# Attention of a fused two-layer transformer kernel: another order of PV, denominator and w2 matmuls, and a third w2 slice buffer

**Trace summary.** One profiled execution on the slowest core, in us unless ns is written; L12 is line 12 of the kernel. 1 busy time (PEld: TensorE's weight loads), 2 busy tenths in 40 slices (PEclk: granted clock), 3 DMA queues, 4 the chain that ended last, 5 costly groups with the idle time before them and its releaser, 6 DMA issues.

```text
span 3339.9 us, 47467 instructions; the slowest of 8 cores (3324.5 to 3339.9 us)
## 1 busy us (share of the span) xinstructions
PE 3070.9 (92%) x15319; PEld 1385.2 (41%) x15626; DVE 1523.4 (46%) x2431; ACT 1526.0 (46%) x2163; POOL 427.9 (13%) x553
## 2 busy tenths in 40 slices
PE   3588999999989999999999999999999999999996
PEld 1143444444444434344434343434343434444443
DVE  4443545454445443434343434343434342155657
ACT  3444454544445453534353535353535352155655
POOL 4030202021110202020202020202020200000000
PEclk8699999999999999999999999999999999999997
DMA  6789665757493938434333333333333327222222
GB/s 133 138 182 210 183 166 162 174 147 185 136 205 117 201 124 173 136 120 139 133 120 128 122 127 123 126 128 121 132 120 133 120 102 243 94 76 89 108 76 101
DMA packets 116350, 463.57 MB, mean 139 GB/s; under 512 B 12464, under 2 KB 20784, under 8 KB 108592
## 3 DMA queue, kind: packets, MB, share of 16 engines
q1 hardware_dynamic: 99744, 392.94, 36.2%
q0 software_dynamic: 12336, 52.90, 11.4%
q10 hardware_dynamic: 4032, 14.68, 1.5%
HBM read 470.43 MB, written 72.35 MB: 163 GB/s over the span
## 4 chain that ended last, share of the span: by engine, by line
PE 74%; DMA 8%; ACT 6%; issue 5%; DVE 4%; POOL 1%; another core or an unknown queue 0%; ACTq 0%; DVEq 0%; SPq 0%; POOLq 0%
PE ps L655 30%; PE ps L763 12%; PE ps L680 8%; PE ps L866 7%; PE ps L743 4%; DMA w1sl<-w1s 4%; PE ps L776 4%; PE ps L869 3%; PE ps L724 2%; ACT pT L1015 2%; DVE o_asm L1279 2%; DMA w1sl<-w 1%; DMA w2sl<-w 1%; ACT rl L1026 1%; ACT rl L1025 1%
## 5 line engine op out<-in xcount | busy, mean ns | idle before, releaser
L655 PE MATMUL ps<-h2n,w1sl 128*128 128x512 bf16 x5370 | 1234.4, 380 | 47.8 <-DMA w1sl<-w1s 15.3
L655 PEld LDWEIGHTS ps<-h2n,w1sl 128*128 128x128 bf16 x5504 | 530.8, 98 | 659.1 <-issue 54.2
L763 PE MATMUL ps<-ffn,w2sl 128*128 128x512 bf16 x2730 | 659.1, 381 | 19.6 <-DMA w2sl<-w 10.2
L1204 DVE SCALAR_TENSOR_TENSOR ffn<-ps,c_cols,gel 128x512 bf16<-128x512 f32 x336 | 252.2, 751 | 686.0 <-PE ps L655 509.7
L997 ACT ACTIVATE gel<-ps,c_cols 128x512 bf16<-128x512 f32 x336 | 230.7, 687 | 458.7 <-PE ps L655 456.6
L763 PEld LDWEIGHTS ps<-ffn,w2sl 128*128 128x128 bf16 x2816 | 262.3, 98 | 330.9 <-issue 59.4
L1015 ACT ACTIVATE pT<-ps,negm 128x1024 bf16<-128x1024 f32 (+3 forms) x312 | 325.8, 1078 | 95.2 <-PE ps L724 95.0
L583 POOL TENSOR_TENSOR t<-qc,tab 128x512 f32<-128x512 bf16 x128 | 163.2, 1275 | 852.5 <-ACT qc L928 666.9
L866 PE MATMUL ps<-xnT,W 128*128 128x512 bf16 x998 | 228.6, 379 | 2.6 <-DVE yh L1287 1.2
L1269 DVE TENSOR_TENSOR pT<-pT,c_mask_pf 128x512 bf16<-128x512 bf16 (+1 forms) x312 | 113.6, 364 | 251.2 <-ACT pT L1015 250.1
L925 ACT ACTIVATE sqb<-ps 128x512 bf16<-128x512 f32 x128 | 76.3, 596 | 287.4 <-PE ps L680 276.6
(11 more groups left out here) (134 smaller groups left out, 2921.3 us busy)
## 6 DMA issues: line engine op xcount, KB each, us to landing
w1sl<-w1s SPq DMA_DIRECT2D x330, 512.0 KB, 4.5
w2sl<-w2s SPq DMA_DIRECT2D x120, 704.0 KB, 4.3
W<-wqks SPq DMA_DIRECT2D x45, 1024.0 KB, 10.3
x<-x SPq DMA_DIRECT2D x32, 512.0 KB, 3.6
out<-x SPq DMA_DIRECT2D x32, 512.0 KB, 2.6
xr<-x ACTq DMA_DIRECT2D x28, 512.0 KB, 6.0
w1sl<-w POOLq DMA_DIRECT2D x22, 512.0 KB, 11.0
w1s<-w1sl SPq DMA_DIRECT2D x22, 512.0 KB, 10.6
```

What stands on the lines that cost most here:

```text
L655: mm = pe.matmul(out=PS[:, 2 * (k % 2) + ga, :], lhsT=w1sl[K % 4][:, kc, ga * 128:(ga + 1) * 128], rhs=h2n[:, kc, :], start=(kc == 0), sto ...
L763: mm = pe.matmul(out=PS[:, c % 2, :], lhsT=w2sl[C % 2][:, fk, :], rhs=ffn[:, fk, :], start=(fk == 0), stop=(fk == PAIRS - 1))
L1204: dve.scalar_tensor_tensor(out=ffn[:, k, :], in0=PS[:, 2 * (k % 2) + 1, :], scalar=b1_c(s // NW, 1, k), in1=gel[k % 2][:], op0=ALU.add, op ...
```

**Old kernel.**

- time, median of 3 runs: 3342.54 us (3340.29 to 3346.13)
- the profiled execution: its time, span of its slowest core: 3341.42 us, 3339.9 us
- TensorE busy, of the span: 3070.9 us, 92%
- VectorE, ScalarE, GpSimd busy: 46%, 46%, 13%
- mean granted TensorE clock, 8 cores: 0.978 to 0.980
- DMA, mean: 139 GB/s
- chain of waits that ended last, by engine: PE 74%, DMA 8%, ACT 6%, issue 5%, DVE 4%
- one w2 or w1 matmul from start to end, mean: 380 ns
- w2 matmuls idle for a w2 slice (first-step load, later loads): 10.2 us, 2.2 us
- w1 matmuls idle for a w1 slice (later loads, first-step load): 15.3 us, 10.3 us

**Reference program.**

```python
def layer(x, wqkv, wo, lg, lb, w1, b1, w2, b2):        # DEPTH = 2, 8 heads of 64, window 512
    q, k, v = heads(shift_token(x) @ wqkv)
    q, k = rotary_xpos(l2norm(q) * qs, l2norm(k) * ksc)
    # each window of 512 queries sees its own keys and those of the window before
    attn = softmax(where(i < j or i > j + 512, -max, 8 * q @ k.T))
    x = x + (attn @ v) @ wo
    h = layernorm(shift_token(x)) * lg + lb
    a, g = split(h @ w1 + b1)                           # 1024 -> 2 * 2730
    return x + (a * gelu(g)) @ w2 + b2                  # 2730 -> 1024

xn = layernorm(x)
s  = layernorm(band(q3 @ k3.T) @ v3)                    # linear attention of span 256, own W_qkv
x  = x + s * silu(layer(layer(xn)))
```

**Patch.** The PV parts of a pair are placed by tables (`PV_SLOT5`, `PV_SLOT4`) close behind the chunks that they need, all but the last part inside the 20 (or 16) chunk slots; the denominator and `dve_o` of a pair stand behind its own last part (`DEN_SLOT5`, `DEN_SLOT4`; for the last pair behind the last chunk). The w2 matmuls are placed by tables too (`FILL5`, `FILL4`, `WO_FILL`): 81 inside and behind the chunk slots instead of 92 for 5-chunk steps, 6 between the `wo` products instead of 4 behind them, and 89 behind the sums of the layer norm instead of 80. The w2 slices get a third buffer, in memory taken from the scratch of software DMA descriptors (`dynamic_dma_scratch_size`), and their waits count by three. The number of matmuls, exponentials and bytes stays as it was. The two lists of semaphores that grow from two to three (`d_f2`, `d_wb2`, `d_w2`) are left out below.

```diff
--- before.py
+++ after.py
@@ -121,8 +121,20 @@
        ([(5, 128, 512)], (128, 512), (128, 256), (128, 256)),
        ([(6, 256, 512)], (256, 512), (256, 384), (128, 256)),
        ([(7, 384, 512)], (384, 512), (384, 512), (128, 256))]
-PV_SLOT5 = {2: (0, 1), 3: (2, 3), 4: (4,)}
-PV_SLOT4 = {1: (0,), 2: (1, 2), 3: (3,)}
+PV_SLOT5 = {2: ((0, 0),), 3: ((0, 1),), 4: ((0, 2),), 5: ((0, 3),), 6: ((0, 4),),
+            9: ((1, 0), (1, 1)), 10: ((1, 2),), 11: ((1, 3), (1, 4)),
+            14: ((2, 0), (2, 1)), 15: ((2, 2),), 16: ((2, 3), (2, 4)),
+            19: ((3, 0), (3, 1), (3, 2), (3, 3)), 20: ((3, 4),)}
+PV_SLOT4 = {2: ((0, 0),), 3: ((0, 1),), 4: ((0, 2),), 5: ((0, 3),),
+            8: ((1, 0),), 9: ((1, 1), (1, 2), (1, 3)),
+            13: ((2, 0), (2, 1), (2, 2)), 14: ((2, 3),),
+            16: ((3, 0), (3, 1), (3, 2), (3, 3))}
+DEN_SLOT5 = {6: 0, 11: 1, 16: 2, 19: 3}
+DEN_SLOT4 = {4: 0, 9: 1, 14: 2, 15: 3}
+FILL5 = {1: 13, 2: 1, 3: 1, 4: 1, 5: 1, 6: 1, 7: 3, 8: 11, 12: 3, 13: 11, 17: 3, 18: 11, 19: 2,
+         20: 19}
+FILL4 = {1: 13, 2: 1, 5: 4, 6: 11, 7: 2, 9: 1, 10: 2, 11: 10, 12: 1, 14: 2, 15: 17, 16: 18}
+WO_FILL = {1: 1, 3: 2, 5: 3}
 UNIT_AT = {0: 0, 1: 1, 3: 2, 4: 3, 6: 4, 7: 5, 9: 6, 10: 7, 12: 8, 13: 9, 15: 10, 16: 11}
 ADD_AT = {1: 0, 2: 1, 4: 2, 5: 3, 7: 4, 8: 5, 10: 6, 11: 7}
 RS_AT = {5: 0, 13: 1}
@@ -151,7 +163,15 @@
     return PV_SLOT4 if n % NW == 0 else PV_SLOT5
 
 
-LATE_AT = (1, 3, 6)
+def den_slot(n):
+    return DEN_SLOT4 if n % NW == 0 else DEN_SLOT5
+
+
+def fill_slot(n):
+    return FILL4 if n % NW == 0 else FILL5
+
+
+LATE_AT = (1, 4)
 
 CB = [0]
 for _n in range(NSTEP):
@@ -159,16 +179,13 @@
 
 
 def fill_edges(n):
-    per = []
+    e = [0]
     if 0 <= n < NSTEP:
-        for j in range(4 * nch(n)):
-            p, ci = divmod(j, nch(n))
-            full = 20 // nch(n)
-            per.append(full - 2 if p and ci in pv_slot(n) else full)
-    rest = [14, 16, 4, 80] if per else [176]
-    e = [0]
-    for x in per + rest:
-        e.append(e[-1] + x)
+        for j in range(4 * nch(n) + 1):
+            e.append(e[-1] + fill_slot(n).get(j, 0))
+        for x in (2, 2, 2):
+            e.append(e[-1] + x)
+    e.append(176)
     return e
 
 
@@ -198,7 +215,7 @@
 
 
 def build_program():
-    nc = bass.Bass("TRN2", target_bir_lowering=False)
+    nc = bass.Bass("TRN2", target_bir_lowering=False, dynamic_dma_scratch_size=8192)
     es = ExitStack()
 
     dr = {}
@@ -272,8 +289,9 @@
     h2n = at("h2n", [128, 8, 512], BF16, o + 2048)
     ffn = at("ffn", [128, PAIRS, 512], BF16, o + 10240)
     w1sl = [at(f"w1sl{i}", [128, 8, 256], BF16, o + 32768 + 4096 * i) for i in range(4)]
-    w2sl = [at(f"w2sl{i}", [128, PAIRS, 128], BF16, o + 49152 + 5632 * i) for i in range(2)]
-    assert base + o + 49152 + 11264 <= nc.sbuf_usable_end
+    w2sl = [at(f"w2sl{i}", [128, PAIRS, 128], BF16, o + (49152, 54784, 65280)[i])
+            for i in range(3)]
+    assert base + o + 65280 + 5632 <= nc.sbuf_usable_end
     junk = at("p1junk", [128, D], BF16, o)
     xn_sb = [at(f"p1xn{i}", [128, D], BF16, o + 2048 + 2048 * i) for i in range(4)]
     x_sb = [at(f"p1x{i}", [128, D], F32, o + 10240 + 4096 * i) for i in range(4)]
...
@@ -413,18 +431,19 @@
 
     def sp_w2(sp, s, c):
         C = s * 8 + c
-        if s == 1 and c < 2:
-            sp.wait_ge(d_wb2[c], 64)
-        sp.wait_ge(pe_w2, C - 1)
-        sp.dma_start(out=flat(w2sl[C % 2]), in_=dr["w2s"][s // NW, c]).then_inc(d_w2[C % 2], 16)
+        if s == 1 and c == 0:
+            for i in range(3):
+                sp.wait_ge(d_wb2[i], 16 * len(range(i, 8, 3)))
+        sp.wait_ge(pe_w2, C - 2)
+        sp.dma_start(out=flat(w2sl[C % 3]), in_=dr["w2s"][s // NW, c]).then_inc(d_w2[C % 3], 16)
 
     def sp_wb1(sp, k):
         sp.wait_ge(d_f1[k % 4], 16 * (k // 4 + 1))
         sp.dma_start(out=dr["w1s"][0, k], in_=flat(w1sl[k % 4])).then_inc(d_wb1[k % 4], 16)
 
     def sp_wb2(sp, c):
-        sp.wait_ge(d_f2[c % 2], 16 * (c // 2 + 1))
-        sp.dma_start(out=dr["w2s"][0, c], in_=flat(w2sl[c % 2])).then_inc(d_wb2[c % 2], 16)
+        sp.wait_ge(d_f2[c % 3], 16 * (c // 3 + 1))
+        sp.dma_start(out=dr["w2s"][0, c], in_=flat(w2sl[c % 3])).then_inc(d_wb2[c % 3], 16)
 
     def sp_w1s(sp, s, k):
         if s == 0:
@@ -489,7 +508,7 @@
             if s >= 0:
                 for k in range(12 if n < NSTEP else PAIRS, PAIRS):
                     sp_w1s(sp, s, k)
-                for c in range(2):
+                for c in range(3):
                     sp_w2s(sp, s, c)
             if n < NSTEP:
                 if s >= 0:
@@ -498,7 +517,7 @@
                 if m < NW:
                     sp_spill(sp, m)
             if s >= 0:
-                for c in range(2, 6):
+                for c in range(3, 6):
                     sp_w2s(sp, s, c)
             if n + 1 < NSTEP:
                 sp_tab(sp, n + 1)
@@ -564,12 +583,12 @@
         pl.dma_start(out=flat(w1sl[k % 4]), in_=dr["w1"][0, k]).then_inc(d_f1[k % 4], 16)
 
     def pool_w2(pl, c):
-        if c >= 2:
-            pl.wait_ge(pe_w2, c - 1)
-            pl.wait_ge(d_wb2[c % 2], 16 * (c // 2))
+        if c >= 3:
+            pl.wait_ge(pe_w2, c - 2)
+            pl.wait_ge(d_wb2[c % 3], 16 * (c // 3))
         else:
             pl.wait_ge(pe_a, 12)
-        pl.dma_start(out=flat(w2sl[c % 2]), in_=dr["w2"][0, c]).then_inc(d_f2[c % 2], 16)
+        pl.dma_start(out=flat(w2sl[c % 3]), in_=dr["w2"][0, c]).then_inc(d_f2[c % 3], 16)
 
     def pool_rot(pl, n, i):
         I = n * 8 + i
@@ -751,21 +770,21 @@
             C = s * 8 + c
             if fk == 0:
                 if s == 0:
-                    pe.wait_ge(d_f2[c % 2], 16 * (c // 2 + 1))
+                    pe.wait_ge(d_f2[c % 3], 16 * (c // 3 + 1))
                 else:
-                    pe.wait_ge(d_w2[C % 2], 16 * (C // 2 - 3))
+                    pe.wait_ge(d_w2[C % 3], 16 * len([q for q in range(8, C + 1) if q % 3 == C % 3]))
                 if c >= 2:
                     pe.wait_ge(v_yc, C - 1)
                 else:
                     pe.wait_ge(v_ff, s * PAIRS + PAIRS - 1)
             if fk == PAIRS - 1 and c == 0:
                 pe.wait_ge(v_ff, s * PAIRS + PAIRS)
-            mm = pe.matmul(out=PS[:, c % 2, :], lhsT=w2sl[C % 2][:, fk, :], rhs=ffn[:, fk, :],
+            mm = pe.matmul(out=PS[:, c % 2, :], lhsT=w2sl[C % 3][:, fk, :], rhs=ffn[:, fk, :],
                            start=(fk == 0), stop=(fk == PAIRS - 1))
             if fk == PAIRS - 1:
                 mm.then_inc(pe_w2, 1)
 
-    def pe_wop(pe, n):
+    def pe_wop(pe, s, n, e):
         if n % NW == 0:
             pe.wait_ge(d_wo, 16 * (n // NW + 1))
         pe.wait_ge(v_o, n * 8 + 8)
@@ -776,6 +795,9 @@
                 mm = pe.matmul(out=PS[:, 2 + c % 2, :], lhsT=wo_sb[:, p, c * 128:(c + 1) * 128],
                                rhs=o_asm[:, p, :], start=(p == 0), stop=(p == 3))
             mm.then_inc(pe_wo, 1)
+            if s >= 0 and c in WO_FILL:
+                q = 4 * nch(n) + WO_FILL[c]
+                pe_fill(pe, s, e[q], e[q + 1])
 
     def pe_stats(pe, n):
         pe.wait_ge(a_ex, CB[n + 1])
@@ -814,28 +836,18 @@
             if n == NSTEP:
                 pe_fill(pe, s, 0, 176)
                 break
-            N = nch(n)
-            for j in range(4 * N):
-                p, ci = divmod(j, N)
-                pe_chunk(pe, n, j)
-                if p:
-                    for c2 in pv_slot(n).get(ci, ()):
-                        pe_pvp(pe, n, p - 1, c2)
+            J = 4 * nch(n)
+            for j in range(J + 1):
+                if j < J:
+                    pe_chunk(pe, n, j)
+                for p, ci in pv_slot(n).get(j, ()):
+                    pe_pvp(pe, n, p, ci)
                 if s >= 0:
                     pe_fill(pe, s, e[j], e[j + 1])
-            J = 4 * N
-            if s >= 0:
-                pe_fill(pe, s, e[J], e[J + 1])
-            for c2 in range(N):
-                pe_pvp(pe, n, 3, c2)
-            if s >= 0:
-                pe_fill(pe, s, e[J + 1], e[J + 2])
-            pe_wop(pe, n)
-            if s >= 0:
-                pe_fill(pe, s, e[J + 2], e[J + 3])
+            pe_wop(pe, s, n, e)
             pe_stats(pe, n)
             if s >= 0:
-                pe_fill(pe, s, e[J + 3], e[J + 4])
+                pe_fill(pe, s, e[J + 4], e[J + 5])
         pe.wait_ge(v_yc, 128)
         for G in range(NG):
             tc, g = divmod(G, 24)
@@ -1096,13 +1108,10 @@
                             act_x(act, n + 1, X_AT[k])
             if n == NSTEP:
                 break
-            N = nch(n)
-            for j in range(4 * N):
-                p, ci = divmod(j, N)
+            for j in range(4 * nch(n)):
                 act_chunk(act, n, j)
-                if p and ci == N - 1:
-                    act_den(act, n, p - 1)
-            act_den(act, n, 3)
+                if j in den_slot(n):
+                    act_den(act, n, den_slot(n)[j])
             act_ln(act, n)
```

(41 more changed lines are left out.)

**Outcome.** Change in run time: -2.8%.

The changed kernel takes 3247.24 us (median of 4 runs, 3239.89 to 3252.87) against 3341.41 us before on the same chip: a ratio of 0.9719, 95% interval 0.9706 to 0.9733, or 94 us less. Times are medians of executions in which no die ran at a lowered clock; the profile of the fifth experiment had such a die, and its rows are of a core of the other one.

The account below looks back on a forecast made before the run. TensorE was taken to bound the attention stage, stalling on short chains through ScalarE and VectorE. Gains of 51 (stalls), 7 (wo), 4 (third buffer) and 2 (step 0), less 3 (scratch), make 61 us: 3282 us, between 3262 and 3316.

Parts of the forecast that it names:

- about 1 us of stall a step: Attention stage: stall expected to remain after the change, as TensorE needs about as long for a pair as ScalarE.
- TensorE bounds the attention stage: Attention stage: TensorE bounds it but stalls on short chains through ScalarE and VectorE, 79 us of listed waits over 16 steps.
- 14 w2 matmuls and three chunks between the PV parts of two pairs: Attention stage: these 14 w2 matmuls (3.1 us) plus three chunks, and 19 (4.1 us) before wo, cover the 3.45 us chain.
- the term of 51 us: Attention stage: gain from removed TensorE stalls, 3.4 us in each of 15 steps, 51 us.
- 4.4 us of stall a step: Attention stage: listed TensorE waits for each of the 15 steps other than step 0, about 4.4 us.
- 12 us of the listed waits to step 0: Attention stage, step 0: some 12 us of the 79 us of waits, since it has no w2 matmuls to hide anything.
- The stalls inside the wo product: wo block: six w2 matmuls inside absorb perhaps 0.5 us of its stalls, 7 us gained.
- The third buffer, put at 4 us: w2 slice loads: the third buffer may take half of the 10.2 us that first-step slices cost, 4 us gained.
- The smaller descriptor scratch: Scratch of software DMA descriptors: 3 us of loss set against the gains.
- the strongest way to a slower kernel: Early steps: GpSimd waits for descriptor room, eight steps lose 10 us each, 3362 us; slower by over 0.2%: chance 0.05.
- Step 0, put at 2 us: Step 0: its shorter tail gives 2 us.

Follow-up runs that it names:

- the fifth experiment: Changed kernel with two w2 slice buffers again and one w2 matmul per 5-chunk step moved ahead of wo: 3278.83 and 3283.06 us, ratio 0.9807.

**Why the prediction was right in direction and too small.**

The forecast was 3282 us, from 3262 to 3316; measured were 3247.24 us, 94 us less than before instead of 61. The mechanism was right, but the sum mis-sized its largest term: it kept about 1 us of stall a step that was not there, and counted too little stall before.

The main cause of the outcome: TensorE's stalls in the attention stage, on ScalarE's exponentials and on the chain logarithms, exponential, product, are gone in all 15 steps that have w2 matmuls: 4.9 us a step between the first score chunk and wo and 0.7 us in wo, together 84 of the 94 us. The full gain needs three parts at once. With the new order but the w2 matmuls spread evenly the kernel took 3300.3 us; with the old order and the uneven placement 3330.2 us; with both but only two w2 slice buffers 3346.2 us, nothing gained, because a late w2 slice took back in the block behind the layer-norm sums (28 to 31 us instead of 22.7) what the attention stage had gained.

Point by point:

- That TensorE bounds the attention stage and stalls on short chains through ScalarE and VectorE: right. TensorE's listed waits of this kind were 79 us before and 14.7 us after, 14.4 of it in step 0.
- That 14 w2 matmuls and three chunks between the PV parts of two pairs, and 19 matmuls before wo, cover the 3.45 us from a pair's first logarithm to the end of its product: right. The product ended 0.3 us before the PV part that needs it. With 8 matmuls there instead of 14 the stage took 3.4 us more.
- That TensorE needs about as long for a pair as ScalarE and so about 1 us of stall a step is left: this step failed, and with it the term of 51 us. Outside step 0 the stage showed no stall of more than 0.3 us. A pair takes 7.35 to 7.4 us from one denominator to the next, and ScalarE has 5 x 1.04 + 1.84 = 7.04 us of work in it. The margin is real but thin: one more copy of 0.52 us a pair on ScalarE cost 0.7 us a step, which puts the margin at 0.29 us a pair.
- That 4.4 us of stall a step were there to be had: also too small. 4.9 us went away. The prediction gave 12 us of the listed waits to step 0, where the trace before has 16.2 us; that leaves 4.2 us a step. The rest stands in other rows: in step 10 there are 0.5 us of a PV part waiting for its own exponential and 0.2 us listed as "issue". The term measured 15 x 4.9 = 73 us, not 51: 15 us of the difference are the stall that was kept, 7 the stall that was not counted.
- The stalls inside the wo product, put at 7 us: they were 0.7 us a step, 11 us, and all went. They stand in no list of waits, since they hide inside a run of matmuls; only start times show them. The Trainium skill, page "Perfetto Trace Analysis", section "Identifying the Most-Contended Engine", warns that matmul busy time is not a good measure of how close a kernel is to its peak, because matmuls are pipelined; the trace agrees, with a wo product that counted as busy for 7.78 us and held 32 x 0.216 = 6.9 us of work.
- The third buffer, put at 4 us in the step that first loads the slices: alone it gave 6 us (ratio 0.9982, 0.9970 to 0.9994), which is right as a size; in the changed kernel the listed waits of w2 matmuls for slices fell from 12.4 to 8.6 us. What the prediction did not see is that the new placement depends on it. By the layer-norm sums 87 w2 matmuls are done, one short of four groups; with two buffers that held back the load of the sixth slice, and behind it in the same queue 2 MB of q and k weights and the seventh slice. One w2 matmul a step moved ahead of wo, still with two buffers, brought the ratio to before from 1.0014 to 0.9807, so the third buffer is one way to free this queue and not the only one.
- The smaller descriptor scratch, put at 3 us of loss, and as the strongest way to a slower kernel: no such cost shows. The kernel before with nothing but the smaller scratch and the third buffer was 6 us faster; the scratch by itself was not run.
- Step 0, put at 2 us: from its first score chunk to wo 2.0 us were gained, and 1.8 us lost again in wo and behind it on the profiled core; on core 0 of the same profiles the three stages took 49.1 us instead of 51.5, so the size was about right there.

In sum 73 + 11 + 6 = 90 us of the 94. The rest was not isolated. Waits of w1 matmuls for w1 slices were 25.6 us before and 9.9 us after on the profiled core, but they lay between 11 and 29 us in the profiles of the experiments, whatever these changed, so they are not claimed for the change.

**What to carry to other kernels.**

Work with no deadline belongs between the end of one unit and the start of the next that waits for it, in the amount that the chain of the other engines takes there; spread evenly, the same work left 3.4 us of stall a step. Before such work is moved, see which counters it drives: buffers that come free by groups, and transfers that stand in the same queue behind them, can take most of the gain back by one matmul too few. Price a part by what it makes possible, too: here the third buffer alone gave 6 us and the uneven placement alone 14, but both stand behind the 94.

**What the runs showed of the hardware.**

- Score chunks on 64 rows between matmuls on 128 rows cost more than their columns. In the changed kernel a slot of one chunk, one PV part and one w2 matmul takes 1.08 us:

```profile
1630.12 0.38 PE L782 MATMUL ps<-ffn,w2sl 128*128 128x512 bf16 x1
1630.43 0.39 PE L743 MATMUL ps<-qT,kT 64*128 64x512 bf16 x2
1630.75 0.61 PE L762 MATMUL ps<-pT,vt 128*128 128x256 bf16 x4
1631.20 0.38 PE L782 MATMUL ps<-ffn,w2sl 128*128 128x512 bf16 x1
```

  At 0.216 us for 512 columns the w2 matmul is one such unit, the PV part two, and the chunk, whose two halves run side by side, one: 0.86 us. Some 0.2 us a slot is left over, 4 us a step over its 20 chunks as an estimate from these rows, and TensorE is not listed as idle in it. The Trainium skill, page "TensorEngine Tiling (Array Packing)", section "Key Properties", says that switching the tiling mode drains TensorE; these rows fit that, with 0.31 us from the w2 matmul to the chunk and 0.32 us from the chunk to the PV part, each instead of 0.216.
- Late transfers out of idle DMA engines. In the kernel with two w2 buffers the 16 us before the held-back sixth slice went out moved 0.75 MB with 15% of the engines' time; the next 14 us moved 4.78 MB at 88%, and the seventh slice came late. Its DMA view of the two stretches, one behind the other:

```profile
DMA packets 146, 0.75 MB, mean 47 GB/s; under 512 B 16, under 2 KB 16, under 8 KB 144
...
q1 hardware_dynamic: 144, 0.72, 15.0%
```

```profile
DMA packets 862, 4.78 MB, mean 341 GB/s; under 512 B 95, under 2 KB 95, under 8 KB 606
...
q1 hardware_dynamic: 862, 4.78, 88.4%
```

  The mean over a step shows neither: it is 35% to 38% in steps 9 to 11 of this kernel, of the kernel before and of the changed one.
- A stop of TensorE was followed by a lower clock. In step 11 of the kernel with two w2 buffers TensorE waited 3.5 us for the slice; from 2079 to 2082 us its granted clock was 0.50 to 0.51, and 44 w2 matmuls took 11.2 us instead of 9.5. The clock made the block behind the sums 1.7 us longer, the stop 3.7 us. Over the 5-chunk steps from 2 to 14 of this kernel that block was 27.7 to 31.2 us at a mean granted clock of 0.89 to 0.95; in step 15, where it was 23.1 us, the clock was 1.00.
